# One whole read of w1, six blocks of w2 kept between mean and rounding, and ScalarE scaling every weight block

### What does this kernel compute?

```python
def weight_quant(w):
    scale = 1.0 / jnp.clip(jnp.mean(jnp.abs(w)), 1e-05)
    return jnp.clip(jnp.round(w * scale), -1, 1) / scale
def act_quant(x):
    scale = 127.0 / jnp.clip(jnp.max(jnp.abs(x), axis=-1, keepdims=True), 1e-05)
    return jnp.clip(jnp.round(x * scale), -128, 127) / scale
def bit_linear(x, w):                     # w1 (4096, 1024), w2 (1024, 4096)
    return einsum('bsd,hd->bsh', act_quant(x), weight_quant(w))
...
h = bit_linear(xn, w1)
h = silu(depthwise_conv1d(h, conv_w, conv_b))     # 3 taps along the sequence
g = silu(bit_linear(h, w2))
x = x + recurrent(xn) * g
```

### Which lines change?

All 16 blocks of w1 get a place of their own (the last one in the buffer of the input rows), are read once, and are all scaled by ScalarE. The first pass of w2 uses slots as rounded blocks of w1 leave them, from step 3 of phase 0; the last six of its sums write their magnitudes elsewhere, so that the six fp32 blocks stay for rounding. Only the other ten are read again. The scaling of w2 begins a step earlier, and the statistics of the rows move from steps 2 and 3 to 5 and 6. The rearranged places of a few buffers are left out below.

```diff
@@ -40,10 +40,15 @@
 SCG = 34
 
 
-PASS1 = [14, 15] + list(range(14))
-PASS1_SLOT = [12, 13] + list(range(14))
-W2A_SLOT = [4, 5] * 8
-W2B_SLOT = [13, 4, 5] * 4 + [13, 5, 13, 5]
+
+
+W1_ORDER = [0, 1, 15] + list(range(2, 15))
+W2_FIRST = [6, 7, 8, 9, 10, 11, 12, 13, 14, 15, 3, 4, 0, 1, 2, 5]
+W2_SLOT1 = [2, 3, 4, 5, 6, 7, 8, 2, 3, 2, 4, 5, 10, 11, 12, 13]
+W2_AGAIN = [6, 7, 8, 9, 10, 11, 12, 13, 14, 15]
+W2_SLOT2 = [4, 5, 13, 4, 5, 13, 5, 13, 5, 13]
+W2_ORDER = [3, 0, 4, 5, 1, 2] + W2_AGAIN
+W2_PASS = 10
 
 
 def row0(i):
@@ -107,9 +112,12 @@
     qs = sbuf("qs", [128, 4, GT], F32)
     g = sbuf("g", [128, D], F32)
     xres = sbuf("xres", [128, D], F32)
+    absb = sbuf("absb", [128, 4, GT], F16)
+    acc = sbuf("acc", [128, 4, GT], F16)
     slot_at += [diag_at + 8192 * s for s in range(3)]
-    slot_at += [w2q_at + 8192 * s for s in range(4)] + [q_at]
-    raw = [at("raw%d" % s, [128, 2048], F32, slot_at[s]) for s in range(14)]
+    slot_at += [w2q_at + 8192 * s for s in range(4)]
+    slot_at += [q_at, q_at + 8192, top]
+    raw = [at("raw%d" % s, [128, 2048], F32, slot_at[s]) for s in range(16)]
     xin = sbuf("xin", [128, 2, D], F32)
     xn32 = sbuf("xn32", [128, 2, D], F32)
     xnb = sbuf("xnb", [128, 2, D], BF16)
...
@@ -181,12 +186,17 @@
     def bf(bank):
         return bank[:, 0:512].bitcast(BF16)
 
-    def slot_loads(s, upto):
-
-        order = (PASS1_SLOT + [2, 3] + W2A_SLOT + W2B_SLOT)[:upto]
-        return order.count(s)
-
-    N_RE, N_W2A, N_W2B = 16, 18, 34
+    def loads_of(s, n1, n2=0):
+
+        return 16 * (1 + W2_SLOT1[:n1].count(s) + W2_SLOT2[:n2].count(s))
+
+    def w2_block(j):
+
+        if j in W2_AGAIN:
+            k = W2_AGAIN.index(j)
+            return W2_SLOT2[k], loads_of(W2_SLOT2[k], 16, k + 1)
+        k = W2_FIRST.index(j)
+        return W2_SLOT1[k], loads_of(W2_SLOT1[k], k + 1)
 
     def first(i):
         return i % GPB == 0
@@ -218,49 +228,45 @@
         for dst, src in consts:
             y.dma_start(out=dst, in_=src,
                         allow_slow_non_contiguous=True).then_inc(S["const"], 16)
-        for j in range(14):
-            y.dma_start(out=raw[PASS1_SLOT[j]][:, :],
-                        in_=din["w1r"][PASS1[j]]).then_inc(
-                            S["raw%d" % PASS1_SLOT[j]], 16)
-            if j == 4:
+        for j in range(16):
+            if j == 5:
                 load_x(y, 1)
-        for j in (14, 15):
-            y.wait_ge(S["sum1"], j - 13)
-            y.dma_start(out=raw[PASS1_SLOT[j]][:, :],
-                        in_=din["w1r"][PASS1[j]]).then_inc(
-                            S["raw%d" % PASS1_SLOT[j]], 16)
-        load_x(y, 2)
+            if j == 10:
+                y.wait_ge(S["cst"], 2)
+            if j == 15:
+                y.wait_ge(S["xn"], 8)
+            y.dma_start(out=raw[j][:, :],
+                        in_=din["w1r"][j]).then_inc(S["raw%d" % j], 16)
+
+        def load_w2(j, slot):
+            y.dma_start(out=raw[slot][:, :],
+                        in_=din["w2r"][j]).then_inc(S["raw%d" % slot], 16)
 
         for p in range(-1, NG + 3):
             for m in range(16):
                 t = 16 * p + m
-                if p == 0 and m == 3:
-                    for j in (14, 15):
-                        y.wait_ge(S["w1q"], j - 11)
-                        y.dma_start(out=raw[j - 12][:, :],
-                                    in_=din["w1r"][j]).then_inc(
-                                        S["raw%d" % (j - 12)], 16)
-                if 4 <= t < 20:
-                    j = t - 4
-                    if j < 2:
-                        y.wait_ge(S["w1q"], j + 5)
+                if 0 <= t < 16:
+
+
+                    k, slot = t, W2_SLOT1[t]
+                    if slot in W2_SLOT1[:k]:
+                        y.wait_ge(S["ws2"], 1 + max(
+                            i for i in range(k) if W2_SLOT1[i] == slot))
                     else:
-                        y.wait_ge(S["ws2"], j - 1)
-                    y.dma_start(out=raw[W2A_SLOT[j]][:, :],
-                                in_=din["w2r"][j]).then_inc(
-                                    S["raw%d" % W2A_SLOT[j]], 16)
-                if 20 <= t < 36:
-                    j = t - 20
-                    s = W2B_SLOT[j]
-                    if j == 0:
-                        y.wait_ge(S["w1q"], 14)
-                    elif j < 3:
-                        y.wait_ge(S["ws2"], 14 + j)
-                    else:
-                        y.wait_ge(S["w2q"], 1 + max(
-                            k for k in range(j) if W2B_SLOT[k] == s))
-                    y.dma_start(out=raw[s][:, :], in_=din["w2r"][j]).then_inc(
-                        S["raw%d" % s], 16)
+                        y.wait_ge(S["w1q"], 1 + W1_ORDER.index(slot))
+                    load_w2(W2_FIRST[k], slot)
+                    if k == 1:
+                        y.wait_ge(S["w1q"], 3)
+                        load_x(y, 2)
+                if 23 <= t < 33:
+
+                    k = t - 23
+                    slot = W2_SLOT2[k]
+                    held = [W2_FIRST[i] for i in range(16) if W2_SLOT1[i] == slot]
+                    held += [W2_AGAIN[i] for i in range(k) if W2_SLOT2[i] == slot]
+                    held = held[-1]
+                    y.wait_ge(S["w2q"], W2_ORDER.index(held) + 1)
+                    load_w2(W2_AGAIN[k], slot)
                 if m in (1, 9) and 0 <= p - 3:
                     i, tl = p - 3, m // 8
                     y.wait_ge(S["fin"], 2 * i + tl + 1)
@@ -314,7 +320,7 @@
             if m == 0:
                 t.wait_ge(S["te"], 4 * p + 4)
             if p == 0:
-                t.wait_ge(S["w1q"], m + 1)
+                t.wait_ge(S["w1q"], W1_ORDER.index(m) + 1)
             if k >= 2:
                 t.wait_ge(S["hev"], k - 1)
             for cc in range(2):
...
@@ -607,23 +612,16 @@
         def quant_w(w, j):
 
             if w == 0:
-                s = j if j < 14 else j - 12
+                s = j
                 dst = w1q[:, 2 * j:2 * j + 2, :, :].rearrange("p a b c -> p (a b c)")
+                v.wait_ge(S["w1s"], W1_ORDER.index(j) + 1)
             else:
-                s = W2B_SLOT[j]
+                s = w2_block(j)[0]
                 dst = w2q[:, 2 * j:2 * j + 2, :].rearrange("p a b -> p (a b)")
-            if w == 0 and j % 2:
-
-                v.wait_ge(S["raw%d" % s], 16 * slot_loads(
-                    s, N_RE + j - 13 if j >= 14 else N_RE))
-                chain(ts(raw[s][:, :], raw[s][:, :], col(SW1), MAGIC,
-                         ALU.mult, ALU.add))
-                chain(ts(raw[s][:, :], raw[s][:, :], MAGIC - 1.0, MAGIC + 1.0,
-                         ALU.max, ALU.min))
-                ts(dst, raw[s][:, :], MAGIC, None, ALU.subtract,
-                   saturate=False).then_inc(S["w1q"], 1)
-                return
-            v.wait_ge(S["w2s" if w else "w1s"], j + 1 if w else j // 2 + 1)
+                k = W2_ORDER.index(j)
+                v.wait_ge(S["w2s"], k + 1)
+                if k:
+                    v.wait_ge(S["w2q"], k)
             chain(ts(raw[s][:, :], raw[s][:, :], MAGIC, MAGIC - 1.0,
                      ALU.add, ALU.max))
             ts(dst, raw[s][:, :], MAGIC + 1.0, MAGIC, ALU.min, ALU.subtract,
@@ -634,6 +632,8 @@
                 v.wait_ge(S["scb"], p + 1)
             if p >= 3:
                 v.wait_ge(S["pf2"], 16 * (p - 3) + 8 + m // 2 + 1)
+            if p == 1 and m == 0:
+                v.wait_ge(S["ws2"], W2_PASS)
             if p == 2 and m in (0, 7):
                 v.wait_ge(S["w2q"], 16 if m else 11)
             v.wait_ge(S["pf1"], 16 * p + m + 1)
@@ -749,11 +749,12 @@
                 if p == 0:
                     if m == 0:
                         quant_w(0, 0)
-                    if m < 15:
-                        quant_w(0, m + 1)
+                        quant_w(0, 1)
+                    if m < 14:
+                        quant_w(0, W1_ORDER[m + 2])
                 j = 16 * p + m - 22
                 if 0 <= j < 16:
-                    quant_w(1, j)
+                    quant_w(1, W2_ORDER[j])
                 i_q = p - 2 if m >= 7 else p - 3
                 k_q = (m - 7) % 16
                 do_q = 0 <= i_q < NG and k_q < 8
@@ -779,8 +780,8 @@
                     row_scale(p - 2)
                 if p == 1 and m == 5:
                     mean_w(1, psH, 2)
-                if has_a and m in (2, 3):
-                    stats(p + 2, m - 2)
+                if has_a and m in (5, 6):
+                    stats(p + 2, m - 5)
                 if has_e:
                     if m == 1:
                         absmax_x(e, 1)
@@ -835,26 +836,23 @@
                  scale=col(RST + tl)).then_inc(S["xn"], 1)
 
         def scale_w(w, j):
-            if w == 0:
-                sl = j if j < 14 else j - 12
-                if j >= 14:
-                    s.wait_ge(S["raw%d" % sl], 16 * slot_loads(sl, N_RE + j - 13))
-                else:
```

(59 more changed lines are left out.)

### What did one profiled run look like?

The page is one execution under the profiler, slowest core; times in us unless marked ns, Lnnn a source line. Parts: engine busy times, 40 slices in busy tenths (PEclk is TensorE's granted clock), DMA queues, the critical chain, the costliest instruction groups (busy, mean ns, idle before and its releaser), DMA issues.

```text
span 1361.6 us, 24884 instructions; the slowest of 8 cores (1348.9 to 1361.6 us)
## 1 busy us (share of the span) xinstructions
PE 1185.6 (87%) x8666; PEld 836.8 (61%) x8666; DVE 892.5 (66%) x1302; ACT 650.6 (48%) x1089; POOL 154.9 (11%) x381
## 2 busy tenths in 40 slices
PE   0135467679999999999999999999999999999997
PEld 0023255457777777777777777777777777777542
DVE  3789956785666657575767575757575665636564
ACT  1234558845454545454544545454545454433530
POOL 0103710020101010101000010101010100000000
PEclk9998689979999999999999999999999999999999
DMA  8847477620121211112111212020211111111212
GB/s 241 264 145 203 162 226 236 216 82 32 32 63 32 63 32 35 60 32 63 32 63 32 63 32 63 22 63 13 63 32 63 33 32 32 32 32 32 63 32 77
DMA packets 24601, 106.33 MB, mean 78 GB/s; under 512 B 2976, under 2 KB 5664, under 8 KB 18080
## 3 DMA queue, kind: packets, MB, share of 16 engines
q1 hardware_dynamic: 24480, 104.74, 25.3%
HBM read 87.95 MB, written 16.78 MB: 77 GB/s over the span
## 4 chain that ended last, share of the span: by engine, by line
PE 77%; DVE 9%; DMA 4%; issue 4%; ACT 3%; SPq 1%; DVEq 0%; POOL 0%; ACTq 0%; POOLq 0%
PE psB L322 16%; PE psE L355 15%; PE psF L355 15%; PE psA L322 14%; PE psC L341 6%; PE psD L341 6%; DVE sb_raw L521 3%; DMA sb_raw<-w1r 2%; DMA sb_raw<-w2r 2%; DVE sb_sums L593 1%; DVE sb_qs L687 1%; PE psG L404 1%; PE psG L307 1%; ACT sb_raw L810 1%; PE psH L307 1%
## 5 line engine op out<-in xcount | busy, mean ns | idle before, releaser
L355 PE MATMUL psE<-sb_w2q,sb_h 128*128 128x512 fp8e4 x1024 | 388.0, 379 | 7.5 <-ACT sb_g L900 3.9
L355 PE MATMUL psF<-sb_w2q,sb_h 128*128 128x512 fp8e4 x1024 | 388.0, 379 | 0.0
L322 PE MATMUL psB<-sb_xqT,sb_w1q 128*128 128x256 bf16 x2048 | 259.1, 282 | 44.6 <-DVE sb_w1q L519 33.4
L322 PE MATMUL psA<-sb_xqT,sb_w1q 128*128 128x256 bf16 x2048 | 252.0, 278 | 19.3 <-DVE sb_w1q L521 11.7
L322 PEld LDWEIGHTS psB<-sb_xqT,sb_w1q 128*128 128x128 fp8e4 x2048 | 206.2, 101 | 100.9 <-issue 48.4
L322 PEld LDWEIGHTS psA<-sb_xqT,sb_w1q 128*128 128x128 fp8e4 x2048 | 203.1, 100 | 71.9 <-issue 22.3
L864 ACT ACTIVATE sb_h<-psD,sb_convb 128x256 f16<-128x256 f32 x256 | 107.6, 473 | 230.9 <-PE psD L341 230.9
L864 ACT ACTIVATE sb_h<-psC,sb_convb 128x256 f16<-128x256 f32 x256 | 107.4, 473 | 219.2 <-PE psC L341 219.2
L687 DVE TENSOR_TENSOR sb_qs<-sb_h,sb_rb 128x1024 f32<-128x1024 f16 x128 | 156.4, 1222 | 44.0 <-ACT sb_rb L810 35.2
L640 DVE TENSOR_TENSOR sb_h<-psB,sb_scolb 128x512 f16<-128x512 f32 x128 | 88.5, 691 | 136.6 <-PE psB L322 136.6
L355 PEld LDWEIGHTS psE<-sb_w2q,sb_h 128*128 128x128 f16 x1024 | 100.3, 98 | 109.9 <-issue 13.6
(11 more groups left out here) (132 smaller groups left out, 1120.1 us busy)
## 6 DMA issues: line engine op xcount, KB each, us to landing
sb_raw<-w2r SPq DMA_DIRECT2D x32, 1024.0 KB, 5.8
sb_raw<-w1r SPq DMA_DIRECT2D x18, 1024.0 KB, 17.9
sb_xin<-x SPq DMA_DIRECT2D x16, 1024.0 KB, 6.0
sb_xres<-x SPq DMA_DIRECT2D x32, 512.0 KB, 5.3
out<-sb_g SPq DMA_DIRECT2D x32, 512.0 KB, 3.9
sb_basis_f<-basis SPq DMA_DIRECT2D x1, 512.0 KB, 7.7
sb_basisT_f<-basisT SPq DMA_DIRECT2D x1, 512.0 KB, 7.8
sb_coef_f<-qc SPq DMA_DIRECT2D x1, 128.0 KB, 3.5
```

The lines of the kernel that those rows point to most:

```text
L322: mm = t.matmul(out=psAB[m % 2][:, cc * 256:(cc + 1) * 256], lhsT=w1q[:, 2 * m + cc, dk, :], rhs=xqT[p % 2][:, dk, :], start=(dk == 0), st ...
L355: mm = t.matmul(out=bank[:, 0:512], lhsT=ring[i % 3][:, c, 1 + tl * 128: 129 + tl * 128], rhs=w2q[:, c, o:o + 512], start=(c == 0), stop=( ...
```

### How long did it take before?

| what | value |
|---|---|
| time, median of 3 runs | 1359.48 us (1358.91 to 1359.69) |
| the profiled execution's own time | 1363.18 us |
| its span on the slowest core | 1361.6 us |
| TensorE busy, whole span | 1185.6 us (87%) |
| TensorE busy, 100 to 200 us | 9.53 + 12.03 + 7.46 + 10.31 + 12.88 us in slices of 20 us |
| TensorE busy, 200 to 300 us | 15.44 + 13.56 + 12.27 + 11.63 + 15.24 us in slices of 20 us |
| TensorE busy, 600 to 1300 us | 697.55 of 700 us |
| VectorE busy, 100 to 200 us | 18.45 + 18.36 + 19.57 + 18.50 + 10.13 us in slices of 20 us |

### Did it help?

The edit saved 1.3% of the run time.

The changed kernel takes 1342.1 us (median of 4 runs, 1340.09 to 1342.59) beside 1359.59 us before: a ratio of 0.9869 (95% interval 0.9852 to 0.9886), about 17.5 us less. The profiled executions differ by more, 1361.6 to 1340.2 us in span, since that of before was itself 3.6 us above its median. All times and ratios are of executions with neither half of the chip in its slower state: two of five with w2 handled as before and one of four with six blocks read again were in it and are left out.

The account below looks back on a forecast made before the run. The prediction took TensorE to be busy without a gap from about 300 us, so the end moves with the filling of the pipeline. Its terms, +5 - 8 - 20 - 6 = -29, gave 1330 us, range 1314 to 1348 us.

Parts of the forecast that it names:

- Term 1: End of w1's sums: the last block, read only after the input rows are normalised at 79.9 us, ends them later, +5 us.
- Term 2: Phase 0: VectorE loses eight scalings of odd w1 blocks, 12.7 us; ScalarE gets them and ten w2 sums; counted -8 us.
- Term 3: First pass of w2: it runs beside phase 0, so some 20 us of 41 us stay behind that phase, -20 us.
- Term 4: Second pass of w2: six blocks need no read, and scaling a step earlier cuts VectorE's waiting for ScalarE, -6 us.
- The way to slower: Phase 0: ScalarE's in-order list stops for whole w2 reads, ten steps take about 138 us; about 1395 us; slower 0.08.

### Why was the prediction right, and where its terms were wrong?

**The main cause.** The kernel is 17.5 us faster because both matrices are rounded sooner. VectorE no longer scales odd blocks of w1 and ends w1's rounding at 169.5 instead of 179.6 us in the profiled executions. The mean of w2, without which w2's rounding cannot begin, is there at 191.6 instead of 213.2 us, since its last sums no longer wait for reads into two slots. With VectorE scaling the odd blocks again the kernel took 1351.87 instead of 1342.1 us, so this part carries about 10 us. With w2 handled as before and all else changed it took 1353.32 us, so w1's part alone gives only some 6 of 17.5: w1 was rounded sooner, but the sums of w2 then waited 14.2 us for reads into two slots (3.4 us in the changed kernel). The two overlap, as links of one chain do.

**What the w2 side consists of.** It is worth 11 to 12 us (1353.32 to 1342.1). Not the blocks kept in fp32: with the six read again the kernel took 1341.25 us. Not the seven slots: with two for the first ten blocks 1342.16 us. Not the earlier places of the sums in ScalarE's list: with the sums back at one in a step the kernel was faster, 1336.04 us. Scaling one step ahead of the rounding in the second pass is worth 4 to 5 us (1345.91 us without it). What is left, some 7 us, is that the last six blocks of the first pass have places of their own and are read before they are summed. No run took this alone, but two runs come near. Both have the sums at one in a step of ScalarE's list; up to the mean they differ in the slots, and in when GpSimd starts. With w2 handled as before (1353.32 us) the sums waited 14.2 us for reads, and from the last w1 rounding to the mean it was 31.5 us by the median of the eight cores; with the new places (1336.04 us) they waited 1.8 us, and it was 24.3 us, 7.2 less.

**Why the earlier sums did not pay.** Two effects stand against each other. From the last w1 rounding to the mean they save some 2 us (24.3 to 22.2 us). But GpSimd builds the convolution's diagonal matrices behind the seventh sum, so it starts sooner (139.8 instead of 146.4 us) and runs beside more of VectorE's w1 rounding, whose instructions last longer there: VectorE's 32 instructions on w1 took 54.0 us in the changed kernel and 45.3 with the sums late. That is read from the traces; GpSimd's start was not moved alone.

**The direction and what sets the end** were right: 1330 us were forecast, between 1314 and 1348, and 1342.1 were measured. The forecast said that the end moves with the filling of the pipeline. Between the profiled executions the start of the second product moved by 302.9 - 281.5 = 21.4 us and the span by 1361.6 - 1340.2 = 21.4 us. That the forecast came this near owes something to luck: its first term was 6.4 us too pessimistic, the others together some 14 us too optimistic.

**Term 1, the late block of w1, +5 us: wrong, it was -1.4.** The forecast let w1's last block be read once the input rows are normalised, and took the end of that, 79.9 us, over from the trace before. It came at 73.9 us; VectorE's 8.11 us wait for input rows, ahead of its sums before, is gone with the move of the statistics. That the block then cost 6.3 us of reading and a sum of 2.3 was as forecast. This was read from the two traces; no run put those statistics back.

**Term 2, VectorE's eight scalings, -8 us: right.** From the first scaling to the last rounding of w1 the time went from 91.2 (88.4 to 179.6) to 82.4 us (87.0 to 169.5), -8.8. With these scalings alone given back to VectorE, the kernel took about 10 us more.

**Term 3, the first pass of w2, -20 us: the wrong size, it was -11.4.** The forecast set 20 us, that stay behind phase 0, against 41 us before. What stays was right: 22.2 us from the last rounding of w1 to the mean (12.9 to the last sum, 9.3 to the mean). The 41 was wrong. It ran from 176.95 to 217.77 us, but w1 was still being rounded until 179.6 us, and the row at 217.77 us is the second scaling; the mean was there at 213.2. Between the same two moments there were only 33.6 us to win from. Even that was a long one: core 1, the slowest before, and core 0 needed 33.6 and 34.4 us, the other six 27.8 to 30.8. By the median of the eight cores the stretch fell from 30.5 to 22.2 us, -8.3. So some 3 of these 11.4 us belong to that execution, whose time was 3.6 us above the median.

**Term 4, the second pass, -6 us: half, -2.9.** From the mean to the last rounding it went from 79.2 to 76.3 us. The six reads saved are worth nothing there: in the changed kernel the first six roundings took 26.2 us with and without them. Scaling a step ahead did save some 5 us there (31.2 us without it), but the moved statistics now stand among these roundings (23.7 us with them at their old steps), so that against the 26.5 us before nothing shows. The ten reads that remain cost some 4 us (1338.01 us without them); without any read the pass still takes 73 us.

**Left out: +3.1 us** between the last rounding and the second product (10.5 to 13.6 us; by the median of the eight cores 9.4 to 11.2), where the moved statistics now stand. It looks like a loss on the chain and is none: with the statistics at their old steps from phase 1 on the kernel took 1341.24 us, because they then stand ahead of the rounding.

On the two profiled cores -1.4 - 8.8 - 11.4 - 2.9 + 3.1 = -21.4, where the forecast summed to -29.

**The way to slower**, that ScalarE stops for every read in phase 0, did not come about: its sums waited 3.4 us for reads in all. Its sum also set ten steps (138 us) against all sixteen of the phase (81 us); with the other six it would have come out longer still.

### What carries over to other kernels?

A part of a change that saves bytes is not a gain where the reads already run beside other work: ask which wait behind them ended last. Measure a term between the same two moments in both kernels and on more than one core, and check which instance of a repeated line a row of the chain is; a start 3 us too early and an end 5 us too late made 7 us of this forecast that were never there. Parts that are links of one chain do not add up, so take each away from the whole and also run it alone. And when work moves in one engine's list, look for what another engine starts behind it, and what that runs beside: the earlier sums saved 2 us where they were aimed and cost more elsewhere.

### What did the runs show of the hardware?

While GpSimd builds the diagonal matrices of the convolution, VectorE's roundings take up to 3.59 us instead of 1.23; two rows of VectorE's timeline after, on either side of the start at 139.78 us:

```profile
137.86 1.23 DVE L527 TENSOR_SCALAR sb_w1q<-sb_raw 128x2048 fp8e4<-128x2048 f32 x1
...
158.49 3.58 DVE L527 TENSOR_SCALAR sb_w1q<-sb_raw 128x2048 fp8e4<-128x2048 f32 x1
```

GpSimd's eight instructions took 28.6 us, 3.6 us each, so a rounding lasts about as long as one of them. Eight of VectorE's instructions were stretched, by some 14.6 us together. With the sums of w2 later in ScalarE's list GpSimd started 6.6 us later, three were stretched, by some 6 us, and GpSimd's eight took 26.1 us. The Trainium skill, SBUF — State Buffer, section "Who interferes with whom", says that VectorE in a two-port mode and GpSimd lock each other out of a shared pair of ports for a whole instruction; the 3.58 us agree with that, though no run here shows which mode VectorE was in. It works the other way too: GpSimd's Newton steps, instructions on 128x2 numbers for the scale of the input rows, took 0.19 us each before (197.5 to 202.2 us, 4.7 us in all), where VectorE was not rounding, and up to 1.26 us beside its roundings after (204.3 to 216.5 us, some 12 us in all).
